# VectorE runs the degree chain and the second layer's rows ahead of the first layer's last four evictions

## The edit

On VectorE, the end of layer 0's loop evicts only the tiles up to 27 ahead of the degree chain; tiles 28 to 31 are evicted inside layer 1's loop over batches of rows, one each after the rows of batches 1, 3, 4 and 5 (before, 28 to 30 stood ahead of the degree chain and 31 after batch 1). On GpSimd, the inverse root of the last group's row sums moves from batch 3 to batch 8, and the identity of the two column groups is added after the last batch's power, where it stood ahead of batch 5's.

```diff
@@ GpSimd @@
             inverse_root(NG - 2)
             for i, (t, n) in enumerate(batches1):
-                if i == 3:
+                if i == 8:
                     inverse_root(NG - 1)
-                if i == 5:
-                    add_identity(0)
-                    add_identity(1)
                 pool.wait_ge(sem["var1_ready"], i + 1)
                 nc.gpsimd.tensor_tensor(rstd4[i % 2][:, 0:n], ve4[i % 2][:, 0:n], half[:, 0:n],
                                         ALU.pow).then_inc(sem["rstd1_ready"], 1)
+            add_identity(0)
+            add_identity(1)
             pool.wait_ge(sem["r3_clamped"], 1)
@@ VectorE, end of layer 0 @@
             nc.vector.tensor_reduce(last_sum, at_bits[3][:, :, 3 * P:GW], AX.X, ALU.add).then_inc(sem["deg_step"], 1)
-            for k in range(NB - 6, NB - 1):
+            for k in range(NB - 6, NB - 4):
                 saved0(k)
@@ VectorE, rows of layer 1 @@
+            saved_after = {1: NB - 4, 3: NB - 3, 4: NB - 2, 5: NB - 1}
             stats1(0)
             scales1(0)
             for i in range(len(batches1)):
                 if i + 1 < len(batches1):
                     stats1(i + 1)
                 low1(i)
-                if i == 1:
-                    saved0(NB - 1)
+                if i in saved_after:
+                    saved0(saved_after[i])
                 if i + 1 < len(batches1):
                     scales1(i + 1)
```

## What the kernel has to compute

```python
h = jnp.maximum(_layernorm(x), 0.0)
# layer 0
hidden = h @ W0 + b0
deg = jnp.sum(A, axis=0)                 # column sums of all 4096 rows
x = x + A @ hidden / deg[:, None]
# layer 1
h = jnp.maximum(_layernorm(x), 0.0)
adj_hat = adj + jnp.eye(n)
rowsum = adj_hat.sum(axis=1)
d = jnp.power(rowsum, -0.5)
x = x + jax.nn.relu((adj_hat * d[:, None] * d[None, :]) @ (h @ weight1))
# layer 2: attention masked by adj;  layer 3: hypergraph step on adj
...
```

## Where the time went without the edit

| | before |
|---|---|
| device time, median of 3 runs | 1339.97 us (1336.94 to 1341.37) |
| span of the profiled execution | 1337.7 us |
| TensorE busy | 1271.0 us (95%) |
| VectorE busy | 1010.9 us (76%) |
| ScalarE busy | 629.3 us (47%) |
| GpSimd busy | 365.4 us (27%) |
| granted TensorE clock, mean | 0.990 of full speed |

### Its profile

The page is one execution under the profiler, slowest core; times in us unless marked ns, Lnnn a source line. Parts: engine busy times, 40 slices in busy tenths (PEclk is TensorE's granted clock), DMA queues, the critical chain, the costliest instruction groups (busy, mean ns, idle before and its releaser), DMA issues.

```text
span 1337.7 us, 26725 instructions
## 1 busy us (share of the span) xinstructions
PE 1271.0 (95%) x9548; PEld 947.8 (71%) x9548; DVE 1010.9 (76%) x2273; ACT 629.3 (47%) x1480; POOL 365.4 (27%) x422
## 2 busy tenths in 40 slices
PE   4899999998999999989999999999999987899998
PEld 3688888873455555557776777776767665688887
DVE  6899999939455555579988978978889987776642
ACT  3486644715322222266556755756666653311111
POOL 1100000013322222223323323332323222465433
PEclk8899999999999999999999999999999999999999
DMA  9999999702112210125653553543545414350500
GB/s 235 255 333 330 401 402 394 305 25 78 36 61 64 63 56 25 48 71 166 195 172 119 170 174 111 176 149 135 182 118 167 135 57 111 87 150 25 150 25 25
DMA packets 122898, 199.93 MB, mean 149 GB/s; under 512 B 13200, under 2 KB 83856, under 8 KB 122768
## 3 DMA queue, kind: packets, MB, share of 16 engines
q1 hardware_dynamic: 115568, 194.04, 45.6%
q10 hardware_dynamic: 7200, 4.20, 1.1%
HBM read 147.85 MB, written 50.33 MB: 148 GB/s over the span
## 4 chain that ended last, share of the span: by engine, by line
PE 69%; issue 13%; DVE 7%; POOL 6%; DMA 2%; ACT 1%; SPq 1%; ACTq 0%; POOLq 0%; DVEq 0%
PE ps L1817 10%; PE ps L1613 8%; PE ps L1614 8%; PE ps L1575 8%; PE ps L1576 8%; PE ps L1726 7%; PE ps L1711 5%; PE ps L1712 5%; POOL ring L687 4%; PE ps L1778 3%; PE ps L1743 2%; DMA acc<-in_adj 2%; DVE ring L789 1%; PE ps L1592 1%; POOL small L680 1%
## 5 line engine op out<-in xcount | busy, mean ns | idle before, releaser
L687 POOL TENSOR_TENSOR ring<-ring 128x512 f16<-128x512 f32 (+3 forms) x133 | 152.1, 1150 | 326.5 <-ACT ring L1487 326.5
L1575 PE MATMUL ps<-val_hi,ring 128*128 128x257 f16 x1024 | 227.1, 274 | 0.0
L1576 PE MATMUL ps<-val_lo,ring 128*128 128x256 f16 x1024 | 226.8, 273 | 0.0
L1613 PE MATMUL ps<-ring,acc 128*128 128x512 fp8e4 x512 | 194.1, 379 | 5.4 <-DVE acc L926 5.3
L1726 PE MATMUL ps<-hnt 128*128 128x512 f16 (+3 forms) x864 | 196.5, 364 | 1.0 <-DVE ring L1035 1.0
L1614 PE MATMUL ps<-ring,acc 128*128 128x512 fp8e4 x512 | 194.0, 379 | 0.0
L789 DVE STREAM_TRANSPOSE ring<-acc 128x1024 uint8<-128x1024 uint8 x128 | 151.4, 1219 | 20.4 <-DMA acc<-in_adj 20.2
L1711 PE MATMUL ps<-val_hi,ring 128*128 128x257 f16 x490 | 136.1, 278 | 18.9 <-POOL ring L687 12.9
L1711 PE MATMUL ps<-val_hi,hs 128*128 128x257 f16 x534 | 145.8, 273 | 0.9 <-DVE acc L1098 0.6
L1743 PE MATMUL ps<-val_hi,hs 128*128 128x257 f16 x534 | 145.8, 273 | 0.0
L1712 PE MATMUL ps<-val_lo,hs 128*128 128x256 f16 x534 | 145.6, 273 | 0.0
(11 more groups left out here) (234 smaller groups left out, 2377.3 us busy)
## 6 DMA issues: line engine op xcount, KB each, us to landing
acc<-in_adj SPq DMA_DIRECT2D x256, 256.0 KB, 7.5
turned_dram<-ring SPq DMA_DIRECT2D x56, 512.0 KB, 2.9
ring<-turned_dram SPq DMA_DIRECT2D x224, 128.0 KB, 2.9
at_dram<-ring SPq DMA_DIRECT2D x32, 512.0 KB, 8.9
ring<-at_dram SPq DMA_DIRECT2D x64, 256.0 KB, 4.0
ring<-at_dram SPq DMA_DIRECT2D x24, 512.0 KB, 3.9
ring<-at_dram SPq DMA_DIRECT2D x9, 1024.0 KB, 9.6
xs<-in_x SPq DMA_DIRECT2D x12, 256.0 KB, 12.3
```

Source lines behind the costliest of these rows:

```text
L687: nc.gpsimd.tensor_tensor(lo2[m % 2][:, k:GW], p2t[m % 2][:, k:GW], hi2[m % 2][:, k:GW], ALU.subtract).then_inc(sem["lo2_done"], 1)
L1575: nc.tensor.matmul(ps[:, k % 8, 0:D + 1], lhs, val_hi0[:, t, 0:D + 1], start=(t == 0), stop=False)
L1576: last = nc.tensor.matmul(ps[:, k % 8, 0:D], lhs, val_lo0[:, t, :], start=False, stop=(t == NB - 1))
L1613: nc.tensor.matmul(ps[:, bank + c, :], g_hi[:, t, c * P:(c + 1) * P], src, start=(t == 0), stop=False)
```

## On the chip

Faster: a run takes 0.59% less time than it did.

The changed kernel took 1332.96 us (median of 9 runs, 1327.12 to 1337.89) beside 1339.81 us for the kernel before (9 runs, 1336.94 to 1341.37): ratio 0.9941, 95% interval 0.9924 to 0.9959, so 0.4 to 0.8% faster. The forecast was 1334.6 us.

What follows compares the result with a forecast made beforehand. TensorE was taken to bound the kernel on both sides of the seam, but not at it. Removing its idle time there gave 1340.0 - 5.4 = 1334.6 us, range 1331.5 to 1338.0 us.

Steps and rivals of the forecast that it cites:

- The size, 5.4 us, to be had at the seam: From 296 to 309 us TensorE is busy 7.64 of 13.00 us; the idle 5.4 us can be had.
- The chain can start about 21 us earlier, set by the eviction of tile 27: VectorE's degree chain can start at about 268.7 us instead of 289.59 us, under TensorE's last four tiles.
- VectorE stays ahead in spite of the evictions between its rows, and the identity is added in time: Layer 1's start: four tiles take VectorE 5.55 us, TensorE 6.7 us; identity added at about 320 us, before TensorE needs it.
- The gain reaches the end: TensorE is busy all the time from 309 us on, so the 5.4 us should reach the kernel's end.
- The way it could have become slower, by late column sums: Chain starts no earlier, evictions fall between rows, late identity stops TensorE at tile 24: about 1342 us; slower: 0.04.

Runs made afterwards that it cites:

- the second: The changed kernel run again with no edit, timed beside 24 runs of the kernel before (median 1339.31 us): 1334.41 us, ratio 0.9966.

## Review

### Why the prediction was right, and where it missed

The main cause of the measured outcome is that VectorE's list no longer puts three evictions, each of which had to wait for TensorE, ahead of a degree chain that needs none of them. Before, TensorE stood still three times at the start of layer 1, 5.85 us from start to start of its matmuls; after, it doesn't stand still there, and layer 1 takes 270.5 instead of 276.4 us. A chain put behind one more eviction gave the opposite: the kernel took 1346.57 us, 7.3 us more than before, and from the end of layer 0 to the first score it lost 7.0 us, one tile time of TensorE.

- **The size, 5.4 us, to be had at the seam.** It held, a little short. It was read as idle time of TensorE in one window; the layer gained 5.9 us, as the idle column leaves out part of each gap. The forecast gain stands between the 6.9 us of the first comparison and the 4.9 us of the second; the forecast time of 1334.6 us is a little above both measured medians, 1332.96 and 1334.41 us.
- **The chain can start about 21 us earlier, set by the eviction of tile 27.** This step missed. It started 17.8 us earlier (271.82 instead of 289.59 us), and against TensorE's first sum of layer 1 the lead grew from 6.3 to 21.3 us, 15.0 us more. What set it was not tile 27 but VectorE's own last column sums, a reduction of 4.42 us that ended at 270.9 us; in the trace of the kernel before it had ended at 267.5 us, just ahead of the evictions of tiles 26 and 27, so that tile 27 looked like the limit. Its date moves from one execution to the next with the loads of the adjacency: in the four traces with the chain ahead of evictions (the changed kernel twice, once with only tiles 30 and 31 behind the chain, where tile 29 then came last, once with the identity's additions put back) VectorE waited 26.6 to 35.6 us for those loads, where it had waited 20.2 us in the trace of before, and the chain started at 271.8 to 280.6 us. This is not the change's doing: with all evictions ahead of the chain, where layer 0 is as before, it waited 32.7 us. The miss cost nothing, because a lead of 13.3 us was already enough: with only tiles 30 and 31 behind the chain the kernel took 1330.86 us and there was no gap either.
- **VectorE stays ahead in spite of the evictions between its rows, and the identity is added in time.** It held: TensorE was busy 13.00 of 13.00 us in both windows behind the seam. The additions ended at 324.5 us; at eight matmuls of 0.22 us a row tile TensorE came to the first block that needs them at about 293.1 + 24 x 1.73 = 334.6 us, an estimate from its pace, 10 us after they were done. With the additions put back to where they had stood, ahead of batch 5's power, the kernel took 1334.08 us, the same as the changed kernel beside it.
- **The gain reaches the end.** It held within what can be told. The stages behind layer 1 took 765.4 us before and 767.6, 766.2, 766.4 and 767.3 us in the four traces with the chain ahead; but with the chain behind all evictions, where nothing was gained, it was 766.1 us too, so the 1.5 us between the one trace of before and the mean of the four is not shown to come from the change.
- **The way it could have become slower, by late column sums.** They did come later than read, but not late: in the trace in which the chain started latest, at 280.60 us, TensorE's first sum of layer 1 was at 298.0 us, still 17.4 us later.

What the forecast did not name is how much the date of layer 0's end moves: 292.1 to 298.0 us in those four traces, as much as the whole gain. So the first comparison showed 0.59% and the second 0.34%, with intervals that overlap only from 0.9950 to 0.9959; the 5.9 us of layer 1 would be a ratio of 0.9956, inside both. Only the length of layer 1, 270.5 or 270.6 us in all four, shows the effect without that noise. The 276.4 us of the kernel before stand on one trace, but its gaps sum to 5.85 us, which is the whole difference.

### What to carry to other kernels

On an engine that runs its list in order, an eviction that waits for another engine's next result holds up everything behind it, so what doesn't need that result goes ahead of it, above all what starts the next stage. Here the gain was the other engine's gap and no more: once the lead covered it, 13 us of lead were worth as much as 21. When such a gain is no larger than the spread of the runs, compare the length of the stage in several traces, from the first to the last event that the change can touch.

### What the runs showed of the hardware

- TensorE's clock did not fall in the gaps of the kernel before (3.34 and 1.92 us idle, granted clock 1.00 in the work behind both), but it did behind a gap of 5.72 us: 0.50 of full speed from 300.76 to 305.80 us. It also fell behind the gap of 2.17 us that followed soon after (0.52 from 309.30 to 312.60 us), so the length of a gap alone does not tell. The Trainium skill, "TensorE: Matmul & The Clock Gate", section "What's actually happening", has it that the clock follows how busy TensorE has been recently; these rows fit that, but no run here varied a gap or the work between two gaps by itself.
- GpSimd's eight additions of the identity slowed VectorE beside them. In the run with the additions put back ahead of batch 5's power, VectorE's four row updates took 2.37 us while GpSimd was at them (L627, 300.85 to 304.6 us), and 1.67 us in the next batch:

```profile
300.85 3.76 POOL L627 TENSOR_TENSOR ring<-ring,ident 128x128 fp8e4<-128x128 fp8e4 x8
...
301.97 2.37 DVE L896 SCALAR_TENSOR_TENSOR xs<-hnt,small,xs 128x256 f32<-128x256 f32 x4
308.70 1.67 DVE L896 SCALAR_TENSOR_TENSOR xs<-hnt,small,xs 128x256 f32<-128x256 f32 x4
```

The Trainium skill, "GPSIMD Engine Reference", section "Key points", says that GpSimd shares its SBUF interfaces with VectorE and contends with VectorE instructions that have two SBUF inputs; these updates read two tiles in SBUF, and the trace agrees, with 0.7 us for the four. In the kernel before, the four updates beside the additions (from 309.49 us) took 2.36 us, and in the changed kernel, where the additions come behind the last row updates, all batches of four took 1.66 or 1.67 us. Here it cost no time, as VectorE was ahead.
